# Multiplying gathered rows by an edge mask in phase A instead of multiplying the factors in phase B

**Profile.** One profiled execution on the slowest core, in us unless ns is written; L12 is line 12 of the kernel. 1 busy time (PEld: TensorE's weight loads), 2 busy tenths in 40 slices (PEclk: granted clock), 3 DMA queues, 4 the chain that ended last, 5 costly groups with the idle time before them and its releaser, 6 DMA issues.

```text
span 12913.3 us, 202506 instructions
## 1 busy us (share of the span) xinstructions
PE 6342.3 (49%) x43467; PEld 5790.8 (45%) x43630; DVE 6903.8 (53%) x29195; ACT 3533.3 (27%) x8507; POOL 5957.1 (46%) x6294
## 2 busy tenths in 40 slices
PE   2244444444467764444444457775444443446776
PEld 1133333333366753333333346675333333335765
DVE  8855555555544555555555554555555555554555
ACT  0122222222244432222222224443222222223444
POOL 0055555555533335555555543334555555553332
PEclk6555555555577775555555557776555555556777
DMA  0033333333433333333333343333333333334333
GB/s 17 24 88 92 91 89 92 91 90 89 105 103 106 109 100 92 92 90 90 92 91 90 89 106 109 106 107 101 89 92 92 91 89 92 91 90 109 110 107 97
DMA packets 1077460, 1190.46 MB, mean 92 GB/s; under 512 B 643604, under 2 KB 647732, under 8 KB 1077428
## 3 DMA queue, kind: packets, MB, share of 16 engines
q1 hardware_dynamic: 877748, 821.70, 21.4%
q0 software_dynamic: 199680, 368.45, 12.9%
HBM read 827.22 MB, written 362.34 MB: 92 GB/s over the span
## 4 chain that ended last, share of the span: by engine, by line
DVE 48%; issue 22%; PE 17%; another core or an unknown queue 9%; DVEq 2%; ACT 1%; ACTq 0%; DMA 0%; SPq 0%
DVE onehots L1054 12%; PE bank L550 10%; PE bank L683 5%; DVE small L1084 3%; DVE small L1076 3%; DVE bank L1071 3%; DVE rows_now L1047 3%; DVE mask L1088 3%; DVE small L1083 3%; DVE small L1087 2%; DVE hidden L1073 2%; DVE small L1082 2%; DVE small L1081 2%; DVE acc L944 2%
## 5 line engine op out<-in xcount | busy, mean ns | idle before, releaser
L651 PE MATMUL bank<-p_all,onehot_t 128*128 x10032 | 2301.4, 424 | 2866.3 <-ACT onehot_t L781 1805.9
L651 PEld LDWEIGHTS bank<-p_all,onehot_t 128*128 128x128 f32 x10032 | 2186.7, 330 | 2917.2 <-issue 2917.2
L524 POOL DMA_INDIRECT got<-qx_table,index x2496 | 2375.5, 952 | 1932.1 <-ACT index L805 1192.2
L537 POOL DMA_INDIRECT got<-y_table,index x1248 | 1184.9, 949 | 2255.3 <-ACT index L846 1817.6
L781 ACT CAST onehot_t<-bank 128x1024 f32<-128x1024 bf16 x630 | 638.1, 1013 | 5556.9 <-remote 4841.2
L524 POOL DMA_INDIRECT k_hot<-qx_table,index x1248 | 1186.5, 951 | 1560.8 <-ACT index L805 1227.9
L550 PE MATMUL bank<-mask,onehots 128*128 128x3 bf16 x4992 | 671.4, 184 | 2166.2 <-DVE mask L1089 1728.7
L550 PEld LDWEIGHTS bank<-mask,onehots 128*128 128x128 bf16 x4992 | 516.7, 104 | 2432.5 <-issue 2327.0
L1116 DVE SCALAR_TENSOR_TENSOR p_all<-iota_b,col_hi,bank 128x104 f32<-128x104 bf16 x3768 | 962.3, 322 | 1068.7 <-remote 623.2
L1054 DVE TENSOR_SCALAR onehots<-iota_b,rows_b 128x128 bf16<-128x128 bf16 x5016 | 919.0, 284 | 838.6 <-remote 448.7
L524 POOL DMA_INDIRECT g_hot<-qx_table,index x1248 | 1180.9, 946 | 380.5 <-issue 380.5
(11 more groups left out here) (167 smaller groups left out, 9192.2 us busy)
## 6 DMA issues: line engine op xcount, KB each, us to landing
onehot_t<-look_hot SPq DMA_DIRECT2D x474, 256.0 KB
k_x<-col_rows SPq DMA_DIRECT2D x318, 256.0 KB
row_hot<-onehots SPq DMA_DIRECT2D x312, 256.0 KB
kept_x<-got SPq DMA_DIRECT2D x312, 256.0 KB
look_hot<-k_x SPq DMA_DIRECT2D x312, 256.0 KB
k_x<-kept_x SPq DMA_DIRECT2D x312, 256.0 KB
look_new<-row_hot SPq DMA_DIRECT2D x159, 256.0 KB
look_new<-col_rows SPq DMA_DIRECT2D x156, 256.0 KB
```

The costliest lines, as they stand in the source:

```text
L524: pool.indirect_dma_start(got[j][:, k, :], None, qx_table, bass.IndirectOffsetOnAxis(ap=index[j][:, k:k + 1], axis=0)).then_inc(a_got[j], 16)
L537: pool.indirect_dma_start(got[j][:, k, 0:HID], None, y_table, bass.IndirectOffsetOnAxis(ap=index[j][:, k:k + 1], axis=0)).then_inc(g_got[j ...
L651: last = mm(bank_p[h][:, k, :], onehot_t[h][:, k, :], p_all[:, ds(ids[k], 1), :].rearrange("p o d -> p (o d)"), start=True, stop=True)
```

**Old kernel.**

| what | us |
|---|---|
| median of 3 runs | 12907.5 (12906.4 to 12926.19) |
| the profiled execution, its own time | 12915.15 |
| its span in the trace | 12913.3 |
| VectorE busy | 6903.8 (53%) |
| TensorE matmul busy | 6342.3 (49%) |
| GpSimd busy | 5957.1 (46%) |
| ScalarE busy | 3533.3 (27%) |

**Task.**

```
for l in range(N_LAYERS):
    f1 = relu(x[row] @ nb_W[l] + nb_b[l])
    f2 = relu(x[col] @ self_W[l] + self_b[l])
    h = relu(concatenate([f1, f2], axis=1) @ att1_W[l] + att1_b[l])
    log_alpha = (h @ att2_W[l] + att2_b[l])[:, 0]
    mask = clip(sigmoid(log_alpha) * (ZETA - GAMMA) + GAMMA, 0.0, 1.0)
    rowsum = segment_sum(mask, row, n) + 1e-06
    d = clip(rowsum ** (-0.5), 0.0, 10.0)
    vals = mask * d[row] * d[col]
    x = segment_sum(vals[:, None] * x[col], row, n)
    out = out + x
x = layernorm(features + out)
```

**Patch.** In phase A, ScalarE multiplies the x half of a kept group by its mask, one group later, after the turned one-hots and ahead of `make_look`; the store to `kept_x` waits for that (`a_xm`) and no longer for the gather. In phase B the factor is d alone: `weigh` is gone, `k_weight` has three buffers instead of two, and ScalarE starts on the first four tiles of a step when VectorE has picked their factors.

```diff
-        k_weight = ring("k_weight", [PARTS, 2, U], F32)
+        k_weight = [sb(f"k_weight{c}", [PARTS, U], F32) for c in range(3)]
...
-                        sp.wait_ge(a_got[j], (l * QUADS + b + 1) * GOT)
+
+                        sp.wait_ge(a_xm[j], l * QUADS + b + 1)
                         sp.sem_inc(sp_go, 1)
                         sp.dma_start(kept_x[ds((b * 3 + j) * PARTS, PARTS), :].rearrange("p (k d) -> p k d", k=U),
                                      got[j][:, :, HID:2 * HID]).then_inc(a_kept[j], 16)
...
                         keep_turned(j % 2, g + 2, g + 1)
+                        if j > 0:
+
+                            act.wait_ge(a_m3, l * GROUPS + g)
+                            for k in range(U):
+                                last = a.activation(got[j - 1][:, k, HID:2 * HID], got[j - 1][:, k, HID:2 * HID], ACT.Copy,
+                                                    scale=mask[:, ds((g - 1) * U + k, 1)])
+                            last.then_inc(a_xm[j - 1], 1)
                         if j < 3:
                             make_look(b, j)
...
-                def scale_rows(to, rows, by, signal):
+                def scale_rows(to, rows, by, signal, picked=None):
                     for k in range(U):
+                        if picked is not None and k % (U // 2) == 0:
+
+                            act.wait_ge(picked[0], picked[1] + (k // (U // 2) + 1))
                         last = a.activation(to[:, k, 0:HID], rows[:, k, 0:HID], ACT.Copy, scale=by(k))
...
-                        act.wait_ge(k_wt, l * (K_STEPS + 1) + b * 6 + (i + 1))
-                        scale_rows(k_x[i % 3], k_x[i % 3], lambda k: k_weight[i % 2][:, 1, k:k + 1], k_xs)
+                        scale_rows(k_x[i % 3], k_x[i % 3], lambda k: k_weight[i % 3][:, k:k + 1], k_xs,
+                                   (k_sel, l * (2 * (K_STEPS + 1)) + (b * 6 + i) * 2))
...
-                                accum_out=k_weight[i % 2][:, 0, e:e + 1])
+                                accum_out=k_weight[i % 3][:, e:e + 1])
...
-                def weigh(j, k, at):
-                    dve.wait_ge(k_sel, l * (2 * (K_STEPS + 1)) + k * 2 + 2)
-                    v.tensor_tensor(k_weight[j][:, 1, :], k_weight[j][:, 0, :], mask[:, ds(at, U)],
-                                    ALU.mult).then_inc(k_wt, 1)
...
-                weigh(0, 0, 0)
...
-                        weigh((i + 1) % 2, k + 1, next_at)
```

More of the change, by code:

```diff
@@ L270, in build @@
         a_got, a_add, a_kept = four("a_got"), four("a_add"), four("a_kept")[:3]
-        a_idx = four("a_idx")
+        a_idx, a_xm = four("a_idx"), four("a_xm")[:3]
         a_hot, a_tr, a_trc, a_p, a_sum, a_sig, a_m3, a_row = (
@@ L282, in build @@
         k_hotin, k_cast = ({c: sem(f"{name}{c}") for c in (0, 2)} for name in ("k_hotin", "k_cast"))
-        k_rows, k_sel, k_wt, k_w, k_xs, g_xs, k_acc = (
-            sem("k_rows"), sem("k_sel"), sem("k_wt"), sem("k_w"), sem("k_xs"), sem("g_xs"),
+        k_rows, k_sel, k_w, k_xs, g_xs, k_acc = (
+            sem("k_rows"), sem("k_sel"), sem("k_w"), sem("k_xs"), sem("g_xs"),
             [sem(f"k_acc{c}") for c in range(3)])
```

**After the run.** Change in run time: +3.6%.

The change makes the kernel slower: 13444.36 us in the median (13289.73 to 13597.48) against 12915.02 us (12899.5 to 12926.19), 10 runs each; the ratio is 1.0361 with a 95% interval of 1.0327 to 1.0396. That ratio is of the nine fast runs (median 13381.75 us, spread 160 us) and leaves out three, of 13512 to 13597 us at the same granted clock of 0.57, that lie over 1.5% above the fastest; the two medians as they stand give 1.041. The spread has grown too, from 27 us to 308 us.

The account below looks back on a forecast made before the run. Phase A was taken as bound by a loop between GpSimd's gathers and ScalarE's index copies. 12907 + 620 (phase A) - 100 (phase B) gave about 13430 us, range 13000 to 13950.

Parts of the forecast that it names:

- Two of four copies of a quad are on the path, those of j = 0 and j = 2; j = 0 gets nothing.: Phase A, ScalarE's index copies: GpSimd idles 7.7 us per pair of groups; the change adds 3.2 us a quad, at j = 2.
- slack used up at times: Phase A, index copies of j = 1 and j = 3: their slack sometimes runs out, about 0.8 us a quad.
- Multiplications 2.0 us.: Phase A, j = 2: eight multiplications ahead of ScalarE's index copy take 2.0 us, at the rate seen in phase B.
- The store adds 1.2 us, as `make_look` hides the rest of a landing of 2.7 us.: Phase A, j = 2: the copy waits for the later store's landing, 2.7 us, mostly hidden by `make_look`; about 1.2 us more.
- phase A was forecast at +620 us: Phase A over three layers: 156 quads times 4.0 us, from 3.2 us on the path plus about 0.8 us.
- Phase B gains 100 us, since TensorE hardly waits for the scaled rows.: Phase B without `weigh`: ScalarE waited 137.9 us in 300 us, TensorE only 1.5 us; so -100 us over three layers.
- Strongest way to the other side: it all fits into idle time.: Multiplications and stores fit idle time, halves start phase B's gathers 2 us earlier: 12600 us; faster was given 0.10.

**Why the prediction was right, and what it had wrong.**

The forecast was 13430 us (13000 to 13950, slower with 0.87); the kernel took 13444 us. That the sum came out so close is luck: it put phase A's cost 65 us and phase B's gain 80 us too low, and the two errors nearly cancelled. Luck too is how often phase A fell into the dearer of its two patterns (below); with the share that the kernel with phase A's part alone showed, the same sum gives about 12915 + 831 - 188 = 13558 us, still in the range.

The main cause of the slowdown: in phase A, GpSimd's gathers wait for ScalarE's copy of the next indices, and the change put two things in series ahead of that copy, eight multiplications and the landing of a store that used to be under way long before. (ScalarE makes one such copy in each of the four bodies j = 0 to 3 of a quad; there are 156 quads in the three layers.) With the phase A part alone the kernel took 13779 us against 12948 (+831 us); with the multiplications alone 13229 (+280), with the late store alone 13276 (+328). In the trace GpSimd's waits at such a copy grew from 7.7 to 10.5 us.

- "Two of four copies of a quad are on the path, those of j = 0 and j = 2; j = 0 gets nothing." Right for the pattern of before, and with the multiplications alone it held exactly: the wait at j = 0 stayed at 7.6 to 7.7 us (the longest one of each layer left out), that at j = 2 went from 7.8 to 9.8 us. With late stores it was the step that failed: in 66 of 156 quads of the changed kernel the waits moved to j = 1 and j = 3, where both copies pay in full, and at j = 3 there is no `make_look` (2.3 us of other work of ScalarE) to hide the landing. I had 0.8 us a quad for "slack used up at times" at j = 1 and j = 3, which is 125 us; the shift cost 211 us, 3.2 us for each of the 66 quads. It also accounts for phase A's part costing +831 us in one kernel and +685 us in the trace of another: 123 quads shifted in the one and 66 in the other, and their phases A differ by 196 us.
- "Multiplications 2.0 us." Right: 2.03 us in the trace, 280 / 156 = 1.8 us a quad in the time. The Trainium skill, page "ScalarE: Activation LUTs", section "Rules for kernel authors", budgets about 0.3 us plus 0.83 ns an element for one activation, an estimate of 0.35 us for 64 elements; the trace agrees, with 0.34 us each, and eight in a row overlap to 2.03 us.
- "The store adds 1.2 us, as `make_look` hides the rest of a landing of 2.7 us." About right where `make_look` is there: the copy waited 1.1 us for it. From the issue of the store to the copy it was 3.1 us in place of 2.7, and from the end of the multiplications 3.4 us. The Trainium skill, page "DMA: Bandwidth & Descriptors", section "Anatomy of one DMA — SWDGE (gpsimd) path", puts a fixed cost of about 2.0 us on one DMA, most of it the confirmation of the last write; it is written for GpSimd's path, while these stores come from the SP queue, and the trace is in line with it, with 2.7 us from the issue of a 256 KB store to the load that waits for its landing in the kernel before, and 3.1 us here; why it is more here was not tested.
- In all, phase A was forecast at +620 us and grew by 684 us in the trace: 3 x 158 = 473 us as the old pattern costs it, where 156 x 3.2 = 499 us were forecast, and the other 211 us from the shift.
- "Phase B gains 100 us, since TensorE hardly waits for the scaled rows." The gain was mis-sized: 180 us in the trace, 188 us with phase B's part alone. I judged the wait for the factors by TensorE alone. ScalarE also copies the indices for GpSimd's gathers there, behind the same multiplications, and GpSimd's wait for that copy fell from 606.3 to 548.4 us in layer 1, when the phase fell from 1177.7 to 1113.9 us. With phase B's part alone, given by whole steps instead of halves, the phases B took 3347 us, by halves 3354 us: so it was not the start by halves that paid. That leaves the dropped multiplication on VectorE, which stood behind a one-hot and a join, and the third buffer for the factors that came with it; they were not parted. That the shorter wait of GpSimd is what carries the gain is read from these waits (547.4 and 544.1 us in layer 1 of the two kernels with phase B's part alone) and was not tested by itself.
- "Strongest way to the other side: it all fits into idle time." It didn't, because ScalarE's idle time lies before the one-hots arrive, not after: in phase A it waits about 15 us, and then everything up to the copy is in series.

What stays open is what tips a quad into the other pattern. It needs late stores: none of the 156 quads tipped with the multiplications alone. The landing of the first group's store is not needed: with that store early 139 of the 156 quads tipped. Nor is that of the third: with it early 43, 49 and none of the 52 quads of the three layers tipped, at no extra price, and the kernel took 1.0346 times before. In both, two of the three stores are late; a single late store was not tried.

**What to carry to other kernels.**

Idle time of an engine is worth nothing to work that is put between the event it waits for and the signal it owes. Before a store is moved behind a new step, look for who waits for its landing: here the buffer's reuse did, and the landing was free only as long as the store left a group earlier. A cost read for the bodies that are on the path today holds only while these stay on it; price the others too, above all one that has less work to hide a landing behind.

**What the runs showed of the hardware that was not expected.**

- Phase A has two stable patterns with the same program and the same data, about 3.6 us a quad apart, and stays in one for tens of quads: in layer 1 of the changed kernel the old one held up to 1900 us, and the new one from 2200 us to the end of the phase. The times of the changed kernel spread over 308 us where before they spread over 27 us; that this comes from the share of quads in each pattern fits the traces (phases A of 3029.1 us with 1 quad in the dear pattern, 3132.2 with 30, 3200.4 with 49), but only profiled executions show the patterns. The other kernels bear it out: with all three stores late and phase B as before the four times spread over 112 us, with the multiplications alone, which never leave the old pattern, over 29 us, and with the third group's store early, where both patterns cost the same, three of the four runs over 21 us (the fourth is the one of 15656.88 us).
- While GpSimd issued gathers back to back, the other engines slowed down after a while: in the trace of before VectorE's small operations on the mask follow each other at 0.2 to 0.4 us around 2127 us, and at 0.7 to 1.9 us between 2138 and 2142 us (in both places but for pairs 0.1 us apart), and ScalarE's next one-hot copy comes 15.7 us after its last operation, 3.7 us after the last gather has been issued. What holds them up was not looked into, and no run shows that the gathers are the cause.
